# Squares of the fourth projection job taken before the gelus on ScalarE

## What was changed

In step 5 of a turn that has a turn before it, ScalarE takes the two squares of the job whose projections were made in that same step, behind the third gate copy and in front of the three gelus. In step 6 it then takes no squares. In all other steps, and where there is no turn before, nothing is changed.

```diff
                 def step(n, now, nxt, prev, new, fresh):
+                    j, tj = job(n, now, nxt)
                     jb, tb = job_before(n, now, nxt)
                     m, tm = back(n, 1, now, prev)
-                    if tb:
+                    if tb and not (prev and n == 6):
                         square(jb, 0, tb)
                         square(jb, 1, tb)
                     if now:
@@
                         gate_copy(0, prev)
                     if prev and n == 5:
                         gate_copy(2, prev)
+                        if tj:
+                            square(j, 0, tj)
+                            square(j, 1, tj)
                         gates(prev)
```

## The computation

```python
q = l2norm(q) * qs                      # per head, 16 heads of 64
k = l2norm(k) * ksc
q = q * cos * scale + rotate_half(q) * sin * scale
k = k * cos * inv + rotate_half(k) * sin * inv
out = local_attention(q, k, v)          # windows of 32 queries, 64 keys
x = out.transpose(0, 2, 1, 3).reshape(b, n, INNER) @ Wo + x
...
xn = (x - mu) / jnp.sqrt(var + 1e-05) * g + bln
a, gate = jnp.split(xn @ W1 + b1, 2, -1)
x = a * jax.nn.gelu(gate, approximate=False) @ W2 + b2 + x
```

## The kernel as it stood

| | before |
|---|---|
| median of 3 runs | 5645.84 us (5634.64 to 5661.94) |
| profiled execution | 5646.26 us, span 5644.5 us |
| TensorE (matmul) busy | 4758.0 us, 84% |
| VectorE busy | 3687.3 us, 65% |
| ScalarE busy | 3161.7 us, 56% |
| GpSimd busy | 2036.1 us, 36% |
| mean granted TensorE clock | 0.916 |

### Profiler output for the unedited kernel

How to read it: one execution, slowest core, us unless ns; L and a number is a source line. 1 busy time by engine, 2 the same in 40 slices (tenths; PEclk the granted TensorE clock), 3 DMA queues, 4 the chain that set the end, 5 groups by cost and what they waited for, 6 DMA issues and landing times. The chain is left out here.

```text
span 5644.5 us, 160430 instructions
## 1 busy us (share of the span) xinstructions
PE 4758.0 (84%) x63808; PEld 2776.6 (49%) x63808; DVE 3687.3 (65%) x5172; ACT 3161.7 (56%) x9549; POOL 2036.1 (36%) x1438
## 2 busy tenths in 40 slices
PE   6888888677777689988988898889998899888886
PEld 3333333222223355655555565556555566555553
DVE  5666777433333577776777777777777677777764
ACT  4444444332322466666666666666666666666664
POOL 2212222100000444544544444444544444444441
PEclk9999999777777799999999999999999999999998
DMA  1000000000000433333334333343333333333332
GB/s 44 0 0 0 0 0 0 23 0 0 0 0 13 115 85 85 82 88 90 84 81 94 89 81 81 84 97 85 84 80 89 89 84 83 86 93 84 82 80 75
DMA packets 197282, 340.10 MB, mean 60 GB/s; under 512 B 63568, under 2 KB 63568, under 8 KB 195024
## 3 DMA queue, kind: packets, MB, share of 16 engines
q1 hardware_dynamic: 196560, 330.14, 24.9%
HBM read 34.19 MB, written 6.29 MB: 7 GB/s over the span
## 5 line engine op out<-in xcount | busy, mean ns | idle before, releaser
L377 ACT ACTIVATE c_Pb<-c_S,c_nb 128x64 f32<-128x64 f32 x3072 | 915.4, 326 | 848.1 <-DVE c_nb L659 848.1
L342 POOL TENSOR_TENSOR c_F<-c_tAB 128x1024 f32<-128x1024 f32 x384 | 907.0, 2362 | 362.3 <-DMA c_QK<-c_F 214.6
L330 POOL TENSOR_TENSOR c_Pb<-c_Pb,c_rs 128x512 f32<-128x512 f32 x384 | 400.3, 1042 | 1460.7 <-DVE c_rs L667 1460.7
L640 DVE SCALAR_TENSOR_TENSOR c_tAB<-c_PA,c_WP,c_base 128x1024 f32<-128x1024 f32 x384 | 492.4, 1282 | 366.3 <-PE c_PA L446 366.1
L377 ACT ACTIVATION_READ_ACCUMULATOR c_Pb<-c_S,c_nb 128x1 f32 x3072 | 673.1, 219 | 0.0
L655 DVE COPY c_VO<-c_PB 128x512 f32<-128x512 f32 x384 | 264.0, 688 | 477.3 <-PE c_PB L481 477.2
L481 PE MATMUL c_PB<-c_WV,xf 128*64 128x256 f32 x3072 | 452.2, 419 | 137.0 <-ACT c_sq L362 137.0
L334 POOL TENSOR_TENSOR c_sq<-c_sq 128x512 f32<-128x512 f32 x384 | 501.3, 1305 | 122.8 <-ACT c_sq L362 119.8
L640 DVE SCALAR_TENSOR_TENSOR c_tAB<-c_PB,c_WP,c_base 128x1024 f32<-128x1024 f32 x384 | 491.8, 1281 | 57.8 <-PE c_PB L446 54.7
L521 PE MATMUL c_S<-c_PTs,c_VE 64*64 64x32 f32 x10752 | 426.9, 221 | 59.4 <-DVE c_PTs L673 28.4
L647 DVE SCALAR_TENSOR_TENSOR c_F<-c_PD,c_F 128x1024 f32<-128x1024 f32 x384 | 466.8, 1216 | 8.9 <-ACT c_PD L368 8.8
(11 more groups left out here) (247 smaller groups left out, 9704.1 us busy)
## 6 DMA issues: line engine op xcount, KB each, us to landing
c_QK<-c_F SPq DMA_DIRECT2D x3072, 64.0 KB, 2.0
c_VE<-c_VO SPq DMA_DIRECT2D x384, 128.0 KB
c_VE<-c_VO SPq DMA_DIRECT2D x384, 96.0 KB
c_stage<-in_w_heads SPq DMA_DIRECT2D x24, 256.0 KB, 2.8
c_WT<-in_w_tails SPq DMA_DIRECT2D x6, 1024.0 KB, 6.6
a_W<-in_w_level SPq DMA_DIRECT2D x1, 3335.5 KB, 10.9
c_WT<-in_w_tails SPq DMA_DIRECT2D x6, 537.5 KB, 4.0
b_W<-in_w_level SPq DMA_DIRECT2D x1, 3133.0 KB, 10.2
```

The lines of the kernel that those rows point to most:

```text
L330: nc.gpsimd.tensor_tensor(p, p, rs[:, n % 2, :].unsqueeze(2).broadcast_to([P, HS, KEYS]), ALU.mult).then_inc(*p_ready.up())
L342: nc.gpsimd.tensor_tensor(F[:, j % 2], tAB[:, j % 2, 0], tAB[:, j % 2, 1], ALU.add).then_inc(*rotated.up())
L377: e = nc.scalar.activation(Pb[:, n % 2, i, :], S[:, n % 2, r, c * KEYS:(c + 1) * KEYS], ACT.Exp, bias=nb[:, n % 2, r * PS + c:r * PS + c + ...
L640: nc.vector.scalar_tensor_tensor(out=tAB[:, kind, half], in0=bank[:, :].unsqueeze(1).broadcast_to([P, 2, SEQ]), scalar=WP[:, 2 * kind + ha ...
```

## Timing with the edit

The edit saved 2.7% of the run time.

| | before | after |
|---|---|---|
| median of 4 runs | 5641.05 us (5634.64 to 5661.94) | 5492.2 us (5480.11 to 5499.49) |
| profiled span | 5644.5 us | 5497.7 us |
| TensorE (matmul) busy | 4758.0 us | 4684.0 us |
| mean granted TensorE clock | 0.916 | 0.930 |

The ratio is 0.9733, 95% interval 0.9714 to 0.9752: the kernel is 2.7% faster. The order changes in 46 of the 48 turns, because in the last two no projection job is left to square; that makes 3.2 us for each turn.

A forecast was written before the change was run, and what follows sets the result against it. The prediction took TensorE in the gelu step to be held by ScalarE's queue order. Of at most 3.4 us per turn it took 2.5 as likeliest: 48 x 2.5 = 120 us, from 5646 to 5525 us, range 5475 to 5600.

The forecast's parts named there:

- The wait for the squares is the bound in this step.: Gelu step: TensorE's value projection waits for squares behind three gelus and two table loads; 137.0 us, 2.4% of the kernel.
- ScalarE's own path is as long as before.: Gelu step: squares end by 3015.3, gelus and loads slide back about 1.1 us, exps still start near 3019.8.
- the way to a slower kernel that was named: Squares wait for VectorE's late second products, low clock moves onto scores; 1 us lost per turn, 5695 us; slower: chance 0.02.
- The reciprocal of the softmax sums, on which the probabilities and the transposes wait, can come 3.4 us sooner, 160 us in all at most.: Reciprocal moves from 3025.58 to about 3022.2: at most 3.4 us per turn, 160 us in 48 turns.
- The new gap in front of the transposes may bring the low clock, so 2.5 us per turn.: TensorE waits some 2.5 us for probabilities; low clock behind may cost up to 2 us; likeliest gain 2.5 us per turn.

## Looking back

### Why the prediction held, and where it was off

The main cause of the measured outcome, 5641.05 us before and 5492.2 us after: TensorE no longer waits for squares that stood behind three gelus and two table loads on ScalarE, and its matmuls behind that wait no longer run at the low clock. With ScalarE's new order kept, and TensorE alone held back to the old moment, the kernel took 5637.56 us against 5632.56 us before: the whole gain was gone. With the old order kept, and TensorE's wait filled with three matmuls whose result nobody reads, it took 5562.47 us: 70 us, nearly half of the gain, is the clock by itself. The turn named below is one of the 46 in which the order changed: it starts with the third gate copy at 3013.56 us before and at 2972.69 us after.

**The wait for the squares is the bound in this step.** Right. Before, TensorE idled 2.87 us in that turn and 137.0 us in all; after, 6.3 us in all. The sum of 137.0 us holds 6 us of waits in other steps that the change could not take away; the 46 turns have 131 us of it. That it is the wait and not the place of the squares is shown by moving only one of the two squares: TensorE waits for the later one, and the kernel took 5629.47 us, a ratio of 1.0001 to before.

**ScalarE's own path is as long as before.** Right. From the third gate copy's start to the first exp it took 6.14 us before (3013.56 to 3019.70) and 6.14 us after (2972.69 to 2978.83). Squares, gelus and loads changed places and their sum did not change. The squares found their products ready (the second table load starts 4.82 to 4.84 us behind the gate copy's start in all 46 turns), so the way to a slower kernel that was named (gelus pushed back by late products) did not come about. The Trainium skill, "ScalarE: Activation LUTs", section "What ACT_TABLE_LOAD costs", measures a load at about 1283 ns and a drain of about 1380 ns with it. The trace after agrees on the load (1283 ns in each of 48 in front of the gelus and 48 behind) but shows no such drain: the load starts 0.02 us after the square ends, and the first gelu starts 0.01 us after the load ends.

**The reciprocal of the softmax sums, on which the probabilities and the transposes wait, can come 3.4 us sooner, 160 us in all at most.** Right for that turn, 3.37 us, but it is no upper bound: the mean over the 46 turns is 3.59 us, 165 us in all. The prediction took one turn for all of them. The stretch from the value projection to the end of the first half's projections, which runs at the low clock, took 4.47 us in that turn, but 5.1 to 5.3 us in 20 of the turns before, and 19 of those 20 gained 4.0 to 4.1 us up to the transposes.

The sum behind the 3.37 us is worth keeping. The end of the first half's projections moved forward by 4.58 us (from 10.78 to 6.20 us behind the gate copy's start): 2.95 us by the earlier start of the value projection and 1.63 us because the stretch from there took 2.84 us instead of 4.47. VectorE then waited 1.13 us for the exps in front of the reciprocal. What is left, 3.4 us, is the gain of the step. This slack is one reason why putting a wait of 1.5 us back in front of the value projection cost so little (ratio 0.9777 instead of 0.9733): in the usual turn it cost 0.37 us. The other is that it closed the gap in front of the transposes, to 1.05 us in most turns, and the low clock behind that gap went from 12 turns to none.

**The new gap in front of the transposes may bring the low clock, so 2.5 us per turn.** The gap came, but the term for it was sized wrong. The 0.9 us per turn taken off the 3.4, some 43 us in 48 turns, was as much as a cost of 2 us in about half of the turns.

In the trace after, the gap was 2.26 to 2.41 us in 35 of the 46 turns, and the clock was lowered behind it in 12 of these 35 and in none of the other 11. In ten of the twelve the next step's scores reached VectorE 0.6 to 1.7 us later behind the transposes than in the other turns, 11.6 us in all; in the other two they wait for a DMA anyway. The whole of the turn behind the transposes grew by 0.31 us on average, 14 us in all. In the run with the 1.5 us wait put back, where the gap was 1.05 us in most turns and no turn had the low clock behind it, the rest of the turn was 0.44 us shorter than in the kernel after, 20 us in all. So the gap cost some 12 to 20 us and not 43; no run changed that gap alone, so a closer figure stays open.

The gain of the 46 turns in the two traces is 165 us less 14 us, some 150 us (the rest of the program took 4 us more, and the spans differ by 147 us), where the prediction had 163 less 43. So it took too little for what the step gains and too much for what the gap costs, and it counted 48 turns where the order changes in 46. The prediction was 5525 us (5646 less 120 is 5526) and the kernel took 5492.2 us.

The prediction also folded the clock into the 3.4 us without pricing it alone. Without the low clock in the kernel before, the change would have had less to win: from the kernel with the wait filled (ratio 0.9879) to the changed kernel (0.9733) it is 1.5%, and not 2.7%.

### What to carry to other kernels

When one engine's queue holds a block that nothing else needs soon (here 4.5 us of gelus and table loads), put what another engine waits for in front of it, all of it: the last of the awaited pieces sets the start. Price a TensorE wait as the wait plus the slower matmuls behind it, then take off what the next bound (here the exps) takes back; the list of waits alone gave 137 us, and the gain was 149 us. Price it over all turns and not from one: the slow stretch behind the wait took 3.9 to 5.3 us. A wait that can't be removed can be filled: three matmuls that nobody reads, written to a bank that was free, made this kernel 70 us faster.

### What the runs showed of the hardware

TensorE's granted clock fell from the full 2.4 GHz to 1.2 GHz behind a single short wait in an otherwise busy stretch. In the turn at 3013.56 us of the kernel before, it was still full in the last 0.87 us of the wait, half (0.50, which is 1.2 GHz) in the matmuls behind it, and full again from about 3023.5 us on (us, busy PE, PEld, DVE, ACT, POOL; granted clock, DMA):

```profile
3019.00:3019.87 0.87, 0.00 (x1) 0.01 (x1) 0.00 (x0) 0.87 (x3) 0.00 (x0) 1.00 0.31 71
3021.00:3022.00 1.00, 1.00 (x5) 0.39 (x2) 0.28 (x1) 1.00 (x8) 0.15 (x1) 0.50 0.44 98
3023.50:3024.18 0.68, 0.68 (x4) 0.56 (x3) 0.00 (x0) 0.00 (x0) 0.00 (x0) 1.00 0.65 145
```

Behind the wait of 2.1 to 3.0 us before, the stretch from the value projection to the first half's projections took 3.9 to 5.3 us in all 46 turns, against 2.84 us at full clock. In the kernel after, the clock was lowered behind the gap in front of the transposes in 12 of the 35 turns in which it was 2.26 to 2.41 us, and in none of the 11 with a shorter gap. Behind a wait of 1.4 to 1.7 us put back in front of the value projection the stretch was slow in 12 of 46 turns. One slow turn of the kernel after, in TensorE's timeline (L510 the transposes, L565 the second value matmul) and in the windows view:

```profile
3359.70 1.12 PE L510 MATMUL c_S<-c,c_Pb 128*128 128x128 f32 x4 [2.27 <-POOL c_Pb L330]
3360.61 1.92 PE L565 MATMUL c_PC<-c_xn,c_WT 128*128 128x512 f32 x2
```

```profile
3359.70:3363.70 4.00, 4.00 (x76) 2.28 (x76) 2.46 (x3) 1.38 (x3) 3.19 (x2) 0.60 0.36 81
```

The transposes took 1.12 us here and the second value matmul 1.92 us; in the turns that kept the full clock behind a gap of 2.27 us they took 0.66 us and 1.02 us. So the same gap costs something in one turn and nothing in another, and only a count over many turns gives its price. The Trainium skill, "TensorE: Matmul & The Clock Gate", section "What's actually happening", says that the throttled state is the default and that activity releases it. The run with the wait filled agrees: with three matmuls of useless work in it the granted clock of the stretch behind was 1.00 instead of 0.60, and the kernel took 5562.47 us against 5632.56 us.
